# A selective scan recast: positions on partitions, running sums by triangular products

## The diff under test

The scan's body is replaced. A step is now one direction, one chunk of 127 positions and one image: 4 x 19 x 2 = 152 steps. Positions lie on partitions, and the 16 state rows of 192 channels along the free axis. Per step, TensorE makes sums of decays from the cumulated steps (12 products of 32 rows of weights and 512 columns into PSUM), ScalarE makes the decay and the gate from them, VectorE makes 16 inputs, TensorE runs 8 triangular products (two state rows each, with the last row of the step before carrying the sum on), VectorE makes 16 states, already times C, and GpSimd adds the 16 up. Products with the identity turn the step's values to positions on partitions and the result back to channels. The softplus and its cumulated sum are made ahead in blocks of two or three chunks with channels on partitions. For the two column directions a transposed copy of x goes through DRAM, and the result is added up in a second array and added to the first at the end. The constant tables change with it, and one matrix of the gate stage is loaded at the start of that stage.

```diff
+CH = 127
+NCH = -(-L // CH)
+BLOCKS = (3, 3, 3, 3, 3, 2, 2)
+DG = 32
+SCALE = 1e12
...
+    pairs = [(n, n + 1) for m in (0, 2, 4, 6) for n in (m, m + N // 2)]
+    NP = len(pairs)
+    blocks, steps = [], []
+    for k in range(K):
+        starts = [sum(BLOCKS[:j]) for j in range(len(BLOCKS))]
+        for j in (range(len(BLOCKS))[::-1] if k % 2 else range(len(BLOCKS))):
+            blocks.append((k, starts[j], BLOCKS[j], len(steps)))
+            own = range(starts[j], starts[j] + BLOCKS[j])
+            for c in (own[::-1] if k % 2 else own):
+                steps += [(k, c, b, len(blocks) - 1) for b in range(B)]
+    Q, NB = len(steps), len(blocks)
+    slots = range(-7, Q + 2)
+    valid = lambda q: 0 <= q < Q
+    first_of = {blk[3]: n for n, blk in enumerate(blocks)}
+    last_step = lambda n: blocks[n + 1][3] - 1 if n + 1 < NB else Q - 1
+    first_in_chain = lambda q: q < B or steps[q - B][0] != steps[q][0]
...
+    order = lambda T: (("exp", T + 1), ("gate", T + 2)) if T % 2 == 0 else (("gate", T + 2), ("exp", T + 1))
...
+        ps_s, ps_sum, ps_m = psum("n_ps_s", 4), psum("n_ps_sum", 2), psum("n_ps_m", 2)
...
+            def free_banks():
+                nonlocal fills
+                if fills >= 2:
+                    pe.wait_ge(taken, fills - 1)
+                fills += 1
+                return 2 * ((fills - 1) % 2)
+            def decay_sums(q, j):
+                k, c, b, n = steps[q]
+                if j == 0 and q == blocks[n][3]:
+                    pe.wait_ge(prepared, n + 1)
+                    if k >= 2:
+                        pe.wait_ge(adiag_in[k % 2], 16)
+                at, off = free_banks(), offset(q)
                 for i in range(2):
+                    t, m, r = (b, 0, 2 * DG * j + DG * i) if j < 2 else (2, 1, HALF * b + DG * i)
+                    mm = nc.tensor.matmul(ps_s[0:CH, at + i, :], cum[r:r + DG, n % 2, t, off:off + CH],
+                                          s.adiag[r:r + DG, k % 2, m, :], start=True, stop=True)
+                mm.then_inc(filled, 1)
...
+            def turn(q):
+                k, c, b, n = steps[q]
+                off, x, half = offset(q), positions(n), slice(HALF * b, HALF * (b + 1))
+                if q >= 2:
+                    pe.wait_ge(r_done, NP * (q - 1))
+                    pe.wait_ge(bc_copied, q - 1)
+                if q >= 4:
+                    pe.wait_ge(y_added, q - 3)
+                if q == blocks[n][3]:
+                    pe.wait_ge(prepared, n + 1)
+                at = slice(off, off + CH)
+                nc.tensor.matmul(ps_m[0:CH, q % 2, 0:EM], dtx[:, n % 2, b, at], s.ident[:, :], start=True, stop=True)
+                nc.tensor.matmul(ps_m[0:CH, q % 2, EM:E], dtx[half, n % 2, 2, at], s.ident[half, half],
+                                 start=True, stop=True)
+                bc, cols = ps_m[0:CH, q % 2, E:E + 2 * N], slice(2 * N * b, 2 * N * (b + 1))
+                nc.tensor.matmul(bc, x[:, b, at], s.x_bc[:, k, b, cols], start=True, stop=False)
+                nc.tensor.matmul(bc, x[half, 2, at], s.x_bc[half, k, 2, cols], start=False, stop=True).then_inc(turned, 1)
...
+            def running_sum(q, p):
+                k, c, b, _ = steps[q]
+                g, rows = NP * q + p, CH if first_in_chain(q) else 128
+                pe.wait_ge(r_done, g + 1)
+                if g >= 2:
+                    pe.wait_ge(h_done, g - 1)
+                n0 = pairs[p][0]
+                nc.tensor.matmul(ps_sum[:, g % 2, 0:2 * E], s.tri[0:rows, k % 2, :],
+                                 hr[0:rows, b, n0:n0 + 2, :].rearrange("p n e -> p (n e)"),
+                                 start=True, stop=True).then_inc(summed, 1)
+            def turn_back(q):
+                b = steps[q][2]
+                pe.wait_ge(y_row, q + 1)
+                pe.wait_ge(r_done, NP * min(q + 3, Q))
+                nc.tensor.matmul(ps_m[:, q % 2, 256:256 + CH], ysl[0:CH, q % 3, 0:EM], s.ident[0:CH, 0:CH],
+                                 start=True, stop=True)
+                nc.tensor.matmul(ps_m[HALF * b:HALF * (b + 1), q % 2, 384:384 + CH], ysl[0:CH, q % 3, EM:E],
+                                 s.ident[0:CH, 0:CH], start=True, stop=True).then_inc(y_back, 1)
+            for T in slots:
+                if valid(T - 2):
+                    turn_back(T - 2)
+                for p in range(NP):
+                    if valid(T):
+                        running_sum(T, p)
+                    if p < 6 and valid(order(T)[p // 3][1]):
+                        decay_sums(order(T)[p // 3][1], p % 3)
+                    if p == 2 and T + 6 in first_of:
+                        steps_of(first_of[T + 6], (0, 1))
+                        steps_of(first_of[T + 6], (2,))
+                    if p == 3 and valid(T + 2):
+                        turn(T + 2)
+                if T + 7 in first_of:
+                    step_rows(first_of[T + 7])
...
+            def decay_of(q, j):
+                if j == 0 and q >= 2:
+                    act.wait_ge(h_done, NP * (q - 1))
+                at = next_banks()
+                nc.scalar.activation(
+                    phi[0:CH, q % 2, :, 64 * j:64 * (j + 1)].rearrange("p n (g e) -> p g n e", e=DG),
+                    ps_s[0:CH, at:at + 2, :].rearrange("p g (n e) -> p g n e", e=DG), ACT.Exp,
+                    scale=-1.0).then_inc(taken, 1)
+            def gate_of(q, j):
+                if j == 0 and q >= 2:
+                    act.wait_ge(r_done, NP * (q - 1))
+                at = next_banks()
+                nc.scalar.activation(
+                    wgt[0:CH, q % 2, :, 64 * j:64 * (j + 1)].rearrange("p n (g e) -> p g n e", e=DG),
+                    ps_s[0:CH, at:at + 2, :].rearrange("p g (n e) -> p g n e", e=DG), ACT.Sigmoid,
+                    bias=s.eps[0:CH, 1:2]).then_inc(taken, 1)
...
+            def fold(q, half):
+                n0 = N // 4 * half
+                a, b = (hr[0:CH, steps[q][2], m:m + N // 4, :] for m in (n0, n0 + N // 2))
+                pool.wait_ge(h_done, NP * q + NP // 2 * (half + 1))
+                if half == 0 and q:
+                    pool.wait_ge(y_row, q)
+                p_.tensor_tensor(quarter[0:CH, half], a, b, ALU.add).then_inc(folded, 1)
+            def rest_of(q):
+                x, y = quarter[0:CH, 0], quarter[0:CH, 1]
+                pool.wait_ge(folded, 2 * (q + 1))
+                link(pool, pool_step, p_.tensor_tensor(x, x, y, ALU.add))
+                link(pool, pool_step, p_.tensor_tensor(x[:, 0:2], x[:, 0:2], x[:, 2:4], ALU.add))
+                if q >= 3:
+                    pool.wait_ge(y_back, q - 2)
+                p_.tensor_tensor(ysl[0:CH, q % 3, :], x[:, 0], x[:, 1], ALU.add).then_inc(y_row, 1)
...
+            def inputs(q, p):
+                b = steps[q][2]
+                if p == 0:
+                    dve.wait_ge(taken, done["gate", q])
+                    dve.wait_ge(bc_copied, q + 1)
+                if q >= 2 and p % (NP // 2) == 0:
+                    dve.wait_ge(folded, 2 * (q - 2) + 1 + p // (NP // 2))
+                for n in pairs[p]:
+                    ins = v_.scalar_tensor_tensor(hr[0:CH, b, n, :], wgt[0:CH, q % 2, n, :], bcs[0:CH, q % 4, n:n + 1],
+                                                  ps_m[0:CH, q % 2, 0:E], ALU.mult, ALU.mult)
+                ins.then_inc(r_done, 1)
+            def states(q, p):
+                b, g = steps[q][2], NP * q + p
+                if p == 0:
+                    dve.wait_ge(taken, done["exp", q])
+                dve.wait_ge(summed, g + 1)
+                for i, n in enumerate(pairs[p]):
+                    ins = v_.scalar_tensor_tensor(hr[:, b, n, :], ps_sum[:, g % 2, i * E:(i + 1) * E],
+                                                  bcs[:, q % 4, N + n:N + n + 1], phi[:, q % 2, n, :],
+                                                  ALU.mult, ALU.mult)
+                ins.then_inc(h_done, 1)
+            def copy_bc(q):
+                dve.wait_ge(turned, q + 1)
+                v_.tensor_copy(bcs[0:CH, q % 4, :], ps_m[0:CH, q % 2, E:E + 2 * N]).then_inc(bc_copied, 1)
...
+            for T in slots:
+                for p in range(NP):
+                    if valid(T + 1):
+                        inputs(T + 1, p)
+                if valid(T - 2):
+                    add_y(T - 2)
+                for p in range(NP):
+                    if valid(T):
+                        states(T, p)
+                if valid(T + 2):
+                    copy_bc(T + 2)
+                if T + 3 in first_of:
+                    prepare(first_of[T + 3])
-            def times_b(u, g, p):
-            def scan_state(u, g, p):
-            def times_c(u, g, p):
...
```

More of the change, by code:

```diff
@@ L181, in _ @@
                 nc.gpsimd.memset(edge, 0.0).then_inc(pads_zero, 1)
-            nc.gpsimd.dma_start(sel1[:, :, :], d["sel"]).then_inc(sel_in, 16)
             nc.gpsimd.dma_start(s.ident[:, :], d["ident"]).then_inc(ident_in, 16)
```

(229 more changed lines are left out.)

384 lines of the change are left out of this document (66 added, 318 removed).

## What the kernel has to compute

```python
dbc = jnp.einsum('bkcl,krc->bkrl', xs, x_proj_w)
dlt, b, c = (dbc[:, :, :R], dbc[:, :, R:R + N], dbc[:, :, R + N:])
dlt = jnp.einsum('bkrl,kdr->bkdl', dlt, dt_proj_w) + dt_proj_b[None, :, :, None]
dlt = jax.nn.softplus(dlt)
dA = dlt[..., None] * A_log[None, :, :, None, :]
phi = jnp.exp(-jnp.cumsum(dA, axis=3))
dbx = dlt[..., None] * jnp.swapaxes(b, 2, 3)[:, :, None] * xs[..., None]
h = phi * jnp.cumsum(dbx / (phi + 1e-12), axis=3)
y = jnp.einsum('bkdln,bknl->bkdl', h, c) + Ds[None, :, :, None]
```

## Baseline

| | |
|---|---|
| median of 3 runs | 3259.14 us (3253.87 to 3268.63) |
| profiled execution, span | 3250.5 us, 3248.5 us |
| VectorE busy | 2706.9 us, 83% |
| TensorE busy, its weight loads | 2236.9 us, 69%; 1148.5 us |
| GpSimd busy | 1958.4 us, 60% |
| ScalarE busy | 1886.0 us, 58% |

### One profiled run, no edit

One profiled execution on the slowest core, in us unless ns is written; L12 is line 12 of the kernel. 1 busy time (PEld: TensorE's weight loads), 2 busy tenths in 40 slices (PEclk: granted clock), 3 DMA queues, 4 the chain that ended last, 5 costly groups with the idle time before them and its releaser, 6 DMA issues. The chain is left out here.

```text
span 3248.5 us, 26416 instructions
## 1 busy us (share of the span) xinstructions
PE 2236.9 (69%) x7538; PEld 1148.5 (35%) x7538; DVE 2706.9 (83%) x2653; ACT 1886.0 (58%) x2077; POOL 1958.4 (60%) x1018
## 2 busy tenths in 40 slices
PE   6566666666666667666676766767666678568996
PEld 3222332333323223222232322323222244248992
DVE  6589999999998998988989899898899957954336
ACT  2656666666665666765656666666576535342336
POOL 0777777777777677866677677776777626500001
PEclk9789888889888898888888888898899898789997
DMA  1000000000000000000000000000000010010210
GB/s 47 2 0 0 0 0 0 0 0 0 0 1 0 0 0 1 0 1 0 0 0 0 0 1 0 0 0 0 0 1 0 0 41 22 0 29 1 61 35 26
DMA packets 6397, 22.26 MB, mean 7 GB/s; under 512 B 1949, under 2 KB 3149, under 8 KB 5482
## 3 DMA queue, kind: packets, MB, share of 16 engines
q1 hardware_dynamic: 5906, 19.32, 2.3%
q0 software_dynamic: 208, 1.41, 0.1%
q10 hardware_dynamic: 168, 0.16, 0.0%
HBM read 19.12 MB, written 1.77 MB: 6 GB/s over the span
## 5 line engine op out<-in xcount | busy, mean ns | idle before, releaser
L560 POOL TENSOR_TENSOR n_inp<-n_inp,n_dtx 128x768 f32<-128x768 f32 x576 | 1191.0, 2090 | 514.5 <-ACT n_inp L498 511.6
L385 PE MATMUL n_ps_y<-s_low,s_ident 128*128 128x384 f32 x2304 | 980.8, 554 | 0.8 <-DVE s_low L674 0.8
L498 ACT ACTIVATE n_inp<-n_cum,s_eps,s_neg_a 128x768 f32<-128x768 f32 x576 | 545.2, 1017 | 193.7 <-DVE s_low L663 179.8
L379 PE MATMUL n_ps_b<-n_split,s_sel 96*128 96x512 bf16 x864 | 247.0, 372 | 494.4 <-DVE s_low L663 476.7
L385 PEld LDWEIGHTS n_ps_y<-s_low,s_ident 128*128 128x128 f32 x2304 | 485.6, 217 | 242.0 <-issue 86.0
L674 DVE TENSOR_TENSOR s_low<-s_low,n_ps_c 128x768 f32<-128x768 f32 x576 | 549.0, 953 | 25.5 <-DVE s_low L663 0.7
L379 PE MATMUL n_ps_c<-n_split,s_sel 96*128 96x384 bf16 x1152 | 321.6, 365 | 353.3 <-DVE s_low L674 348.2
L663 DVE TENSOR_TENSOR_SCAN s_low<-n_decay,n_h_last,n_ps_b 128x768 f32<-128x768 f32 x288 | 522.2, 1813 | 37.7 <-DVE n_ps_b L646 30.5
L646 DVE TENSOR_TENSOR n_ps_b<-n_inp,n_ps_b 128x768 f32<-128x768 f32 x432 | 413.1, 956 | 132.3 <-PE n_ps_b L379 116.9
L493 ACT ACTIVATE n_decay<-n_dt,s_neg_a 128x768 f32<-128x768 f32 x576 | 492.0, 925 | 31.6 <-DVE s_low L663 26.2
L507 ACT ACTIVATE s_low<-n_ps_x 128x768 f32<-128x768 f32 x144 | 116.6, 809 | 437.6 <-PE n_ps_x L379 437.1
(11 more groups left out here) (206 smaller groups left out, 2985.7 us busy)
## 6 DMA issues: line engine op xcount, KB each, us to landing
s_tw<-in_tw SPq DMA_DIRECT2D x8, 648.0 KB, 4.7
p_ti<-in_ti SPq DMA_DIRECT2D x8, 432.0 KB, 3.7
f_x<-in_x SPq DMA_DIRECT2D x2, 864.0 KB, 9.0
g_x<-in_x SPq DMA_DIRECT2D x2, 864.0 KB, 9.3
c_x<-in_x SPq DMA_DIRECT2D x2, 864.0 KB, 8.1
s_xp<-in_xp POOLq DMA_DIRECT2D x1, 1296.0 KB, 13.2
out<-s_x SPq DMA_DIRECT2D x1, 864.0 KB, 4.6
s_c<-in_c SPq DMA_DIRECT2D x1, 576.0 KB, 9.2
```

Source lines behind the costliest of these rows:

```text
L379: mm = nc.tensor.matmul(out, s.sel[:, bass.ds(n, 1), lo:lo + EM].rearrange("p a c -> p (a c)"), split[:, par, ty, a:b], start=True, stop=True)
L385: mm = nc.tensor.matmul(ps_y[:, i, 0:PIECE], s.ident[:, :], hc[:, hc_slot, i * PIECE:(i + 1) * PIECE], start=start, stop=stop)
L498: nc.scalar.activation(inp[:, slot(u, 0, n), :], cum[:, u % 2, :], ACT.Sigmoid, scale=s.neg_a[:, ecol(t), k * N + n:k * N + n + 1], bias=s ...
L560: p_.tensor_tensor(x, x, dtx[:, u % 2, :], ALU.mult).then_inc(qdx_ready, 1)
```

## Expected

The prediction took VectorE and TensorE taking turns to bound the new scan: 152 steps of 19.7 us, about 3,000 us, plus 15 us of lead-in and 735 us unchanged, gave 3,750 us, range 3,330 to 4,280 us.

## On the chip

The edit cost 56.0% of the run time.

The kernel after the change took 5086.45 us (5081.56 to 5091.78, 4 runs) against 3258.01 us: 1.5605 times the time before, 95% interval 1.5564 to 1.5645. That is outside the range of the prediction, on the side that was forecast.

The account below looks back on a forecast made before the run.

Parts of the forecast that it names:

- The direction and the chain: Scan: VectorE and TensorE take turns, TensorE only two triangular products ahead of the states; slower 0.77, faster 0.20.
- VectorE's step: Scan: 32 products at 11.2 us, about 13 us a step with additions, copies and preparation; 1,980 us in all.
- 192-element instruction: VectorE in the scan: a product over 192 elements should take about 350 ns.
- ScalarE stays below: Scan: six activations of 1,024 elements at about 1.2 us and a table load keep ScalarE below the step's 19.7 us.
- The pairs of 32-row products overlap: TensorE's decay sums: a step takes 17.5 to 20 us if the two of a pair run at once, 20.5 to 24 otherwise.
- the price of a column on TensorE behind the wait: TensorE's f32 products: 2.2 ns a column from the old scan, 1.7 ns from a later stage.
- The six products, four pairs and transposes: TensorE's work after idling: products 4 to 5 us, overlapping pairs 3.5 to 4.5, transposes about 1.5.
- A plain step: Scan: one of 152 steps takes 19.7 us, about 3,000 us for all.
- the part ahead of the owed work: Start of a step: some 8.5 us in which TensorE does two triangular products and two pairs of sums, then idles.

## Review

### Why the prediction was wrong

**The direction and the chain were right.** The prediction, 3,750 us against the measured 5,086, said that VectorE's work alone would be shorter than before, but that VectorE and TensorE take turns: TensorE may run only two triangular products ahead of the states, and the states stand behind all inputs of the next step. The trace shows just that: in a plain step TensorE makes two triangular products and two pairs of sums and then waits, mostly 2 to 3.3 us, for VectorE's first states. VectorE's step was put at 13 us; it is busy 1,138 us in 87.5 steps, 13.0 us. Its 192-element instruction was put at 0.35 us and takes 0.33 to 0.37. ScalarE stays below, with 8.8 us a step.

**The pairs of 32-row products overlap, as the prediction took it.** It left open whether the two sums of decays of a pair, each with 32 rows of weights, run at once, and reckoned with the case that they do. At full clock a pair of products of 512 columns takes 1.05 us from its start to the start of what follows, where a single product of 384 columns takes 0.85. The Trainium skill, "TensorE: Matmul & The Clock Gate", Part 3 on packing small matmuls, says that products on different row groups run at once. The trace agrees: 1.05 us for the two.

**The step that failed is the price of a column on TensorE behind the wait.** The prediction took it from the old scan (2.2 ns) and a later stage (1.7 ns), as if it stayed with the change. Behind the wait a triangular product over 384 columns takes 1.58 us from start to start, 4.1 ns a column. The six products, four pairs and transposes that TensorE then owes were put at 9 to 11 us and take 20.5. With the wait filled and the clock at 1.00 the same work took 11.1 us, so the sum of the products and their price at full clock were right; that the clock would stay as it was in the old stages was taken over without a reason. A plain step came to 27.2 us in place of 19.7, which is 1,140 us in 152 steps. It would have been more, but the part ahead of the owed work took 6.7 us in place of 8.5. The 28 preparations of a block had no term in the step and lengthen theirs by 7.8 us each, some 220 us. The two together are about the 1,336 us by which the forecast was short.

**The main cause is TensorE's clock.** It was granted at 0.63 on average in the scan, against 0.88 before: 1.00 for some 7 us of a step and 0.50 for some 20. It falls at the wait that the new order makes in every step. Filling TensorE's waits with products whose result nobody uses, with the change's order and work kept (but for the adding of an older result, which moved by two pairs of states and takes 0.5 us a step), brought the clock to 0.94 and the time from 5086 to 3954 us. The half clock thus accounts for 1,133 of the 1,828 us lost, less at most some 75 us for that move. Another 190 us, an estimate from the clock that was still not at full, belong to it too. The Trainium skill, "TensorE: Matmul & The Clock Gate", Part 1, says that the slow state is the default and activity releases it. The trace agrees as to the fall at a wait; but here the release came only after some 20 us in which TensorE's records had no gap.

**What follows the wait decides how long the half clock lasts.** With the sums behind the wait over 128 rows instead of 32, the wait and the fall remained, but the clock was back after 3 to 14 us instead of 17 to 31 (between 2,000 and 2,600 us of both runs), and the kernel took 4404 us although each pair of sums cost more at full clock. If the wait alone decided, that run should have taken some 6,400 us, by the estimate made ahead of it. Few rows or overlap as the reason is left open.

**The wait itself is the smaller part.** Making VectorE alternate pair by pair, so that TensorE need not wait long in each step, took the kernel to 3828 us: 1,259 us saved, where the bare waits of 3.7 us a step are worth about 560. Its clock was still only 0.83, for some waits remained, 14 of 3.3 to 5.5 us behind the preparation of a block and ten of 0.4 to 0.8 us for a PSUM bank between 1,500 and 3,000 us, and each led to another stretch at half clock.

**Even at full clock the change would not have won in this order.** A step at full clock takes 17.6 us in the run with its wait filled. The old scan spent 2,523 / 152 = 16.6 us on the same share of the work. A step in which VectorE prepares a block (three scan instructions of about 2 us and one product of 2.1, 28 times) takes 25.5 us at full clock with all long waits filled, 7.9 us more. That makes about 150 and 220 us, with 31 us outside the scan some 400 of the 500 us that the clock leaves; the rest is not accounted for, and none of it was tried by a run. In the alternating order a plain step at full clock took 16.1 us. With the 7.9 us of a block from the other order and 757 us outside the scan, full clock throughout would bring that order to about 3,430 us, an estimate and still above the old 3,258; no run shows it.

### What to carry to other kernels

A price per column of TensorE read in one stage holds only for that stage's clock; before carrying it over, look at which waits the new order gives TensorE and what products stand behind them. A short wait that recurs in every step, followed by products that use few rows, cost several times its own length here (9.4 us of half clock behind 2.86 us), and work that nobody uses in the wait is a quick way to find out. The wait came of an order in which one engine does all of one kind and then all of another; alternating in small pairs took most of it away.

### What the runs showed of the hardware

- TensorE without a gap is no sign of a full clock: some 20 us of back-to-back records at 0.50 in every step of the kernel after, and 14 us behind a wait of only 0.79 us in the run with all long waits filled.
- A wait like that of the kernel after (3.07 us in the step read) was followed by a recovery in about 3 us where the sums behind it used all 128 rows.
- Which waits take the clock down is not shown by their length. With VectorE alternating, waits of 0.39 us among products of 12 and 32 rows were followed by a fall, and waits of 0.93 us ahead of products with 127 rows were not. In the old scan TensorE waited 428 times between 600 and 2,200 us, up to 6.6 us long, and its clock was 0.88 to 0.89 in each stretch of 500 or 600 us.
- Added products made a kernel faster: 8 a step, 936 us less.
